# Two root-gated fills removed, and the opening fills tied to the steps of the first layer norm

## What was changed

In TensorE's list the two fills on both sides of `weigh.0.1` go. The opening fill is cut from 28 to 22 products, and two more follow after each of the eight steps of the first layer norm, from its sums to its last scalar step, ahead of the first transposes. The rest of the list is only wrapped anew.

```diff
-    score.3.2.0 score.3.2.1 lam.0 final.0.0 final.0.1 final.0.2 weigh.0.0 lam.1 fillD.1.15 weigh.0.1 fillD.1.29
-    fillM.11.15.53 fillM.11.15.54 fillM.11.15.55 final.1.0 fillM.11.8 fillM.11.15.57 fillM.11.15.58 fillM.11.15.59
-    final.1.1 fillM.11.12 weigh.0.2 final.1.2 fillM.11.3 turn.0 fillM.11.3 lam.2 weigh.1.0 fillD.2.14 weigh.1.1
+    score.3.2.0 score.3.2.1 lam.0 final.0.0 final.0.1 final.0.2 weigh.0.0 lam.1 weigh.0.1 fillM.11.15.53
+    fillM.11.15.54 fillM.11.15.55 final.1.0 fillM.11.8 fillM.11.15.57 fillM.11.15.58 fillM.11.15.59 final.1.1
+    fillM.11.12 weigh.0.2 final.1.2 fillM.11.3 turn.0 fillM.11.3 lam.2 weigh.1.0 fillD.2.14 weigh.1.1 weigh.1.2
...
             pe.wait_ge(stilled, 1)
-            keep_busy(pe, handoff.still, psO, 28)
+            keep_busy(pe, handoff.still, psO, 22)
+            for step in range(SUMS, FIXED + 1):
+                pe.wait_ge(s_ln[0], step)
+                keep_busy(pe, handoff.still, psO, 2)
             pe.wait_ge(ident_in, 16)
             turn_h()
```

More of the change, by code:

```diff
@@ L54 @@
     score.2.1.1 score.2.2.0 score.2.2.1 queries.3 score.3.0.0 score.3.0.1 score.3.1.0 values.3 score.3.1.1
-    score.3.2.0 score.3.2.1 lam.0 final.0.0 final.0.1 final.0.2 weigh.0.0 lam.1 fillD.1.15 weigh.0.1 fillD.1.29
-    fillM.11.15.53 fillM.11.15.54 fillM.11.15.55 final.1.0 fillM.11.8 fillM.11.15.57 fillM.11.15.58 fillM.11.15.59
-    final.1.1 fillM.11.12 weigh.0.2 final.1.2 fillM.11.3 turn.0 fillM.11.3 lam.2 weigh.1.0 fillD.2.14 weigh.1.1
-    weigh.1.2 fillD.2.4 final.2.0 fillM.12.20 final.2.1 turn.1 final.2.2 fillM.12.2 lam.3 weigh.2.0 final.3.0
-    weigh.2.1 weigh.2.2 fillM.13.1 final.3.1 turn.2 final.3.2 fillM.13.3 weigh.3.0 fillM.13.2 weigh.3.1 fillM.13.6
-    weigh.3.2 fillM.13.4 turn.3
+    score.3.2.0 score.3.2.1 lam.0 final.0.0 final.0.1 final.0.2 weigh.0.0 lam.1 weigh.0.1 fillM.11.15.53
+    fillM.11.15.54 fillM.11.15.55 final.1.0 fillM.11.8 fillM.11.15.57 fillM.11.15.58 fillM.11.15.59 final.1.1
+    fillM.11.12 weigh.0.2 final.1.2 fillM.11.3 turn.0 fillM.11.3 lam.2 weigh.1.0 fillD.2.14 weigh.1.1 weigh.1.2
+    fillD.2.4 final.2.0 fillM.12.20 final.2.1 turn.1 final.2.2 fillM.12.2 lam.3 weigh.2.0 final.3.0 weigh.2.1
+    weigh.2.2 fillM.13.1 final.3.1 turn.2 final.3.2 fillM.13.3 weigh.3.0 fillM.13.2 weigh.3.1 fillM.13.6 weigh.3.2
+    fillM.13.4 turn.3
 """
```

## The program it belongs to

```python
def reference(x, ...):
    x = x + stieltjes_layer(layernorm(x))        # stage 1, 16 heads of 8, causal
    x = x + six_local_attention_and_ffn_layers(layernorm(x))   # stage 2
    return x

def stieltjes_attention(Q, K, V):                # stage 1
    s = Q @ K.T * scale                          # causal
    lam = max(s) + 1
    for _ in range(4):                           # Newton
        d = maximum(lam - s, EPS)
        w = where(mask, 1 / d, 0)
        f, fp = sum(w) - 1, -sum(w * w)
        lam = lam - f / fp
    p = 1 / maximum(lam - s, EPS), masked, divided by its sum
    return p @ V
```

## Baseline

| | before |
|---|---|
| median of 3 runs (lowest, highest) | 659.38 us (658.45, 660.62) |
| profiled execution, its own time | 661.6 us |
| span of its slowest core, shown here | 659.8 us |
| spans of the 8 cores | 652.5 to 659.8 us |
| TensorE busy | 546.4 us (83%) |
| VectorE busy | 491.8 us (75%) |
| ScalarE busy | 470.9 us (71%) |
| GpSimd busy | 370.3 us (56%) |
| granted TensorE clock, 130 to 150 us | 0.50 of full |
| granted TensorE clock, 160 to 180 us | 1.00 of full |

### Its profile

One profiled execution on the slowest core, in us unless ns is written; L12 is line 12 of the kernel. 1 busy time (PEld: TensorE's weight loads), 2 busy tenths in 40 slices (PEclk: granted clock), 3 DMA queues, 4 the chain that ended last, 5 costly groups with the idle time before them and its releaser, 6 DMA issues.

```text
span 659.8 us, 20297 instructions; the slowest of 8 cores (652.5 to 659.8 us)
## 1 busy us (share of the span) xinstructions
PE 546.4 (83%) x8332; PEld 389.3 (59%) x8332; DVE 491.8 (75%) x1003; ACT 470.9 (71%) x769; POOL 370.3 (56%) x251
## 2 busy tenths in 40 slices
PE   8826031229888899999999999999999999999996
PEld 4413020107544668676867676777777676767675
DVE  3899999997462876767686768787778768676853
ACT  3699999995874456676858575857686866758563
POOL 1379999896650746464545537372727354545520
PEclk8865555558989999999999999999999999999999
DMA  8100000000000482707371564438351927073520
GB/s 221 47 0 0 0 2 0 0 0 1 1 1 1 133 216 52 176 13 189 126 177 43 135 189 104 115 100 225 89 131 37 233 78 193 6 170 83 127 71 16
DMA packets 37755, 57.79 MB, mean 88 GB/s; under 512 B 3808, under 2 KB 30944, under 8 KB 36384
## 3 DMA queue, kind: packets, MB, share of 16 engines
q1 hardware_dynamic: 37664, 56.49, 33.4%
HBM read 19.26 MB, written 0.26 MB: 30 GB/s over the span
## 4 chain that ended last, share of the span: by engine, by line
PE 54%; DMA 5%; issue 3%; DVE 2%; POOL 1%; ACT 1%; SPq 1%; POOLq 0%; DVEq 0%; ACTq 0%
PE pb L1063 12%; PE pb L1129 7%; PE pb L1080 6%; PE pb L1100 5%; PE pb L1072 5%; PE pb L1141 5%; PE pb L1165 4%; DMA vr<-v 3%; PE pb L1110 3%; PE pb L1186 2%; PE pb L1146 2%; PE pb L1091 1%; PE pb L1155 1%; POOL m L1372 1%; PE pb L1161 1%
## 5 line engine op out<-in xcount | busy, mean ns | idle before, releaser
L1378 POOL TENSOR_TENSOR pr<-pr,rsum 128x512 f32<-128x512 f32 x48 | 49.5, 1042 | 158.2 <-DVE rsum L1458 158.2
L322 POOL TENSOR_TENSOR W<-W 128x1280 f32<-128x1280 f32 x49 | 112.5, 2319 | 31.6 <-ACT W L586 31.6
L1411 DVE TENSOR_TENSOR m<-pb,tab 128x1024 f32<-128x1024 f32 x96 | 111.8, 1217 | 24.5 <-ACT sq L1244 23.9
L586 ACT ACTIVATE W<-S,lam 128x512 f32<-128x512 f32 (+3 forms) x256 | 118.1, 549 | 1.6 <-DVE lam L720 1.0
L1372 POOL TENSOR_TENSOR m<-m 128x1024 f32<-128x1024 f32 x48 | 112.2, 2358 | 2.9 <-DVE m L1411 2.9
L727 DVE BATCH_NORM_STATS2 stats<-W 128x6 f32<-128x512 f32 (+3 forms) x256 | 103.3, 477 | 11.2 <-ACT W L592 7.1
L1430 DVE SCALAR_TENSOR_TENSOR nf<-pb,m 128x1024 f32<-128x1024 f32 x48 | 58.7, 1222 | 39.1 <-POOL m L1372 15.6
L1366 POOL TENSOR_TENSOR sqs<-sq 128x512 f32<-128x512 f32 x48 | 61.2, 1275 | 38.2 <-ACT sq L1244 38.1
L1244 ACT ACTIVATE sq<-pb 128x1024 f32<-128x1024 f32 x48 | 49.3, 1028 | 30.1 <-PE pb L1063 30.1
L1249 ACT ACTIVATE pb<-pb,cst 128x512 f32<-128x512 f32 x48 | 31.7, 661 | 39.3 <-PE pb L1080 39.3
L1100 PEld LDWEIGHTS pb<-qkn 64*32 64x32 f32 x3072 | 44.9, 107 | 24.2 <-issue 24.2
(11 more groups left out here) (158 smaller groups left out, 1145.9 us busy)
## 6 DMA issues: line engine op xcount, KB each, us to landing
qkn<-nf SPq DMA_DIRECT2D x96, 256.0 KB, 3.9
vr<-v SPq DMA_DIRECT2D x12, 768.0 KB, 6.1
wqkv_sb<-wqkv SPq DMA_DIRECT2D x12, 384.0 KB, 6.3
wqkv_odd<-wqkv SPq DMA_DIRECT2D x12, 384.0 KB, 5.9
wo_sb<-wod SPq DMA_DIRECT2D x6, 512.0 KB, 4.5
vr<-v SPq DMA_DIRECT2D x18, 128.0 KB, 6.5
w_sb<-w1d SPq DMA_DIRECT2D x6, 341.0 KB, 6.3
rope<-consts SPq DMA_DIRECT2D x1, 1536.0 KB, 12.8
```

Of the source, the lines that this page charges most:

```text
L322: engine.tensor_tensor(w, w, w, ALU.mult).then_inc(square_due(i, h)[0], 1)
L586: ins = nc.scalar.activation(W[:, i % WRING, h, c], S[:, q % SRING, h, c], ACT.Abs_reciprocal_sqrt, bias=lam[:, q, m:m + 1])
L1378: nc.gpsimd.tensor_tensor(x, x, rsum[:, g % 2, :].unsqueeze(2).broadcast_to([P, 8, 2 * WIN]), ALU.mult)\
L1411: nc.vector.tensor_tensor(out[:, g % 2, :, :].rearrange("p b n -> p (b n)"), bank(f"qk{g}"), tab[:, n % 2, kind, :, :, :].rearrange("p b a ...
```

## Timing with the edit

The edit cost 1.1% of the run time.

| | before | after |
|---|---|---|
| median, first chip | 659.68 us | 667.67 us, ratio 1.0108 (1.0067 to 1.0149) |
| median, second chip | 661.29 us | 668.35 us, ratio 1.0105 (1.0081 to 1.0129) |
| profiled execution, its own time | 661.6 us | 669.73 us |
| span of its slowest core, shown here | 659.8 us (core 5) | 667.9 us (core 2) |
| end of stage 1, cores of that execution | 209.3 to 213.2 us, median 211.0 | 198.8 to 202.0 us, median 200.2 |

The change made the kernel 1.1% slower. The last two rows are worked out from the traces: stage 1 ends with its last transposes, and a body is the stretch from one output projection of stage 2 to the next, one of two chunks of one layer. Stage 1 became 10.8 us shorter in the median core.

What follows compares the result with a forecast made beforehand. ScalarE was taken to set the pace around the first change, held up by TensorE's order; 659.4 less 8.8 for its waits and 0.5 for the opening gave 650.1 us, range 647.5 to 653.5.

Steps and rivals of the forecast that it cites:

- the late fills held ScalarE up: Stage 1, around `weigh.0.1`: fills delay `final.1.0` and `final.1.1`, so ScalarE stands 7.43 and 1.69 us; both waits fall.
- The size of that gain: Stage 1, ScalarE's two waits for final scores: 9.1 us, less 0.3 for small new waits, so 8.8 us.
- small new waits: Stage 1: allowance of 0.3 us taken off the 9.1 us of ScalarE's removed waits.
- The opening: Start, ahead of the transposes: ten more, paced products cover TensorE's idle 1.27 us, for a gain of 0.5 us.
- faster first projections: Start of the kernel: with the gap covered, the first projections run faster, within the 0.5 us gain.
- this should reach the end of the stage and the kernel: After ScalarE's removed waits: the last step's roots start right behind, so the 8.8 us should carry through to the end.
- The way to a slower end: ScalarE's wait only moves to the last step's roots, starting fills delay transposes 0.9 us: 660.3 us; chance of slower 0.02.

Runs made afterwards that it cites:

- the root fills alone taken out: Against the kernel before, only the two fills around `weigh.0.1` taken out, opening fill kept at 28, 44 zero products added in idle time: 649.44 us, 0.979.

## Review

### Why the prediction was wrong: the gain of stage 1 did not reach the end

The main cause: the change took 72 of TensorE's instructions away ahead of stage 2 and so moved stage 2's code against the blocks of 256 in which TensorE's instructions are loaded, and stage 2 lost more than stage 1 gained. With 36 zero products (and their 36 weight loads) put back where TensorE was idle for 25 us anyway, the changed kernel took 648.84 us instead of 668.35 us on the same chip, where the kernel before took 661.29 us.

- **That the late fills held ScalarE up was right.** The prediction had ScalarE stand 7.43 us and 1.69 us for scores that TensorE brought late, after three fills too many. Both waits are gone in the changed kernel.
- **The size of that gain was a little low.** It said 8.8 us, 0.3 us of small new waits taken off. One new wait of 0.42 us came on the slowest core, but three later ones of ScalarE shrank by 1.1 us together. With the root fills alone taken out and the count of instructions kept, the median core ended stage 1 10.7 us earlier (200.3 instead of 211.0 us).
- **The opening was small, as said, and can't be told from nothing in the time.** The prediction counted 0.5 us for the paced opening fill. With the old opening fill the kernel took 649.44 us beside 648.84 us, so no run shows the 0.5 us. The faster first projections that it hoped for are in the traces of a few cores: from the first transposes to the first scores the changed kernel and the one with 36 products have 5.2 to 5.3 us on every core; with the old fill the kernel before has 6.4 us on two of its eight cores, and the one with the root fills alone taken out 7.2 us on one. The 38 products did hold the transposes back on one core of the changed kernel's first profile, by 0.2 us.
- **The step that failed: "this should reach the end of the stage and the kernel".** The first half held, the second did not. Stage 2 was taken to follow unchanged, without a reason given; none of its lines changed, but all its instructions moved. In the weighing of a layer's first chunk TensorE stopped for up to 3.0 us in mid-run instead of at most 1.6 us. On some cores the granted clock then fell to 0.50, its lower level, and a body of some 35 us took 40 to 41. On the slowest cores stage 1 ended 11.4 us earlier, the first body began 3.2 us later after it, and the eleven bodies took 16.2 us longer, 15.2 us of it in three such bodies.
- **The way to a slower end was another than the one named.** The prediction saw it in ScalarE's wait moving to the last step's roots and in the opening fill (660.3 us). ScalarE waited 0.42 us ahead of the last step's roots, and the opening fill cost nothing that the time shows.

Why the new place is worse, the traces show in numbers. In the changed kernel the 256 instructions ahead of the stop are short ones for the most part, 58 weighing products and most of 64 score products; TensorE ran through them in 4.4 us in the median of six cores and five layers (4.1 us on the second chip), against 5.9 us before, when longer products were among them. The next block had that much less time, and it travels while the next layer's weights keep the DMA engines 96% busy.

The blocks themselves can be seen. In the changed kernel six cores have whole records, with 23 stops of 0.15 us or more at these places, and at each of them TensorE went on 1.3 to 1.6 us after an instruction packet of 16,384 bytes had landed; in the kernel before it was 1.2 to 1.6 us at 21 stops. The packet itself took about 1.1 us in the changed kernel and 1.3 us before; what costs time is that it sets off late, in the median 2.8 us after TensorE had entered the block ahead (3.8 us before). So the next block was there after some 5.3 us, when TensorE needed it after 4.4; before it was there after some 6.6 us, needed after 5.9. These sums are of medians; single stops are longer.

Cutting the weight transfers of layers 2 to 5 took the stops away with the code left at the bad place: 643.6 and 644.7 us on the two cores that kept their clock. And moving the old kernel's code to the same bad place, by 92 products in idle time, left its stage 1 as it was and lengthened its eleven bodies from 375.0 to 379.2 us to 383.0 to 388.0 us, on four cores that kept their clock.

The Trainium skill's page "Runtime: NRT & Kernel Launch", section "Instruction fetch mechanics", says that an engine's code is refilled in blocks of 16 KiB, 256 instructions, and that crossing a border is mostly hidden. The profile agrees on the block: 67 packets brought 1.10 MB, 16.4 KB each. On the second point it differs where the DMA engines are full: the border cost up to 3.0 us.

One part is seen in the traces and was not tried in a run of its own. The changed kernel also waits longer for the rotated queries and keys, which a DMA brings (3.5 to 10.0 us a core in its two profiles, 0.5 to 2.1 us before), and its first body starts 1 to 3 us later after stage 1. Both hang on the place of the code: with the 36 products the waits are 0.5 to 1.4 us and the first body comes 46.7 to 48.3 us after stage 1 (46.8 to 48.9 us before, 48.2 to 51.1 us in the changed kernel), and the waits in the old kernel moved by 92 products are 4.0 to 7.8 us on the cores that kept their clock. With small weight transfers they stay (4.5 and 6.1 us), if none of them is over 0.8 us from layer 2 on, so the weights are at most a part of their cause. At all 121 of these waits in the two profiles an instruction packet was under way during the transfer, though more than half of all such transfers met none; in 115 of them the last of the transfer's 16 parts landed over 0.5 us after the fifteenth, which happened to 5 of the 831 that met none. So the packets probably hold one part of these transfers back; that is read from what coincides, not shown by an experiment.

### What to carry to other kernels

In a long unrolled program, instructions added or taken out early move all later code against its blocks: after any such change compare the stages that were not touched, on the slowest core and not only on the median one, and look for "issue" waits in the middle of a run of equal instructions. If one grew, pad the engine's list in its idle time to the old count; that separates what the change does from where it puts the rest. Where a border can be chosen, keep it out of dense short instructions that run while large transfers are under way.

### What the runs showed of the hardware

- TensorE can run out of instructions: stops of up to 3.0 us in the kernel after (3.5 us on the second chip), at the same count of instructions in every layer (2560 apart) and in both kernels.
- TensorE went on 1.2 to 1.6 us after the packet with the next 256 instructions had landed, at 44 stops in the first profiles of the two kernels. While weights were loaded the packet set off 2.8 to 3.8 us after TensorE had entered the block ahead (medians), with the weights cut 1.2 us.
- 128 products and their weight loads, 256 instructions, bring the code back to the same place: 92 products added in the old kernel gave the stops of 72 instructions taken away.
- A stop of 3.0 us was followed by 6 us at 0.50 of the clock with TensorE busy all the time, which cost about as much again. The length of a stop alone did not decide that: in the same profile the granted clock fell to 0.50 for 3.4 us after a stop of 1.4 us on core 5, and stayed at 1.00 after one of 2.1 us on core 6.
